# Residual steps through sums of logarithms and a polynomial in the tangent, and squared lengths summed on VectorE

## The chip, the cores and the metric

The kernel runs on all 8 cores of one Trainium2 chip. Each core runs the same program on its own inputs: it computes one batch entry's recurrent part in full and a quarter of that entry's 1024 rows (256 rows, two tiles of 128) after it. The cores exchange nothing. The metric is the device time of the slowest core, in microseconds (us), lower is better.

## The reference, cut to what matters

The kernel is a chain of four parts: an LSTM, a Mamba block, a transformer block in hyperbolic space, and a gated feed-forward part. The change touches the third part alone:

```python
def expmap0(v):
    n = _norm(v)
    return jnp.tanh(n) * v / n

def mobius_add(x, y):
    x2 = jnp.sum(x * x, -1, keepdims=True)
    y2 = jnp.sum(y * y, -1, keepdims=True)
    xy = jnp.sum(x * y, -1, keepdims=True)
    num = (1 + 2 * xy + y2) * x + (1 - x2) * y
    den = (1 + 2 * xy + x2 * y2).clip(EPS)
    return num / den
...
    attn_t = g_msa * logmap0(attn_out)
    x = mobius_add(residual, expmap0(attn_t))
...
    ff = plin(plin(xm, w_f1, b_f1), w_f2, b_f2)
    ff_t = g_mlp * logmap0(ff)
    return mobius_add(residual, expmap0(ff_t))
```

`plin(x, w, b)` is `expmap0(logmap0(x) @ w + b)`, and `logmap0(x)` scales x by the inverse hyperbolic tangent of its clipped length over its length. So the inner length of the feed-forward is a sum of squares over its 1024 hidden values per row.

## The kernel before, in words

The program is a chain of stages. Each stage is one block: every engine has its own list of instructions, engines meet only through semaphores, and all of them leave a block together and jump to the next. On SyncE (SP) each block begins by clearing the semaphores of the block before. The order of the work within a block is the written one. After the attention, four blocks run one after another on 256 rows, and then the gated feed-forward:

- `hyper_residual` with the tag r1_ (lines 2205 to 2293): ScalarE (ACT) squares the product `lin` (L2229), the gated product `w` (L2231) and the residual `x` (L2232). VectorE (DVE) forms `w` (L2255) and sums the squares over each row (L2258, L2261, L2268); GpSimd (POOL) multiplies x by w (L2249) and DVE sums that too (L2270). A row's factors are [128, 2] columns. ACT takes the logarithm and two exponentials for the factor `rho` of the logarithmic map (L2234, L2235), then logarithm, exponentials and tangent for the length after it (L2237 to L2241). Twelve DVE operations on columns (L2275 to L2286) make the factor `c1` of x, and three (L2272, L2287, L2288) the factor `c2` of w. ACT scales x by c1 (L2244), DVE adds c2 times w (L2291).
- `norm_modulate` (tag n2_): a layer norm with modulation, then the rows are turned by TensorE (PE).
- `feed_forward`: PE multiplies by the first weights in eight chunks of 128 hidden values (L2322), ACT adds the bias (L2344), DVE squares each chunk (L2357). Then for each of the two row tiles m, PE accumulates the second product over the eight chunks (L2329, `ps_fo`) and behind it the squared length, by eight products of a chunk's squares with a column of ones (L2334, `ps_n`). An fp32 product is two passes in the trace. When both tiles' lengths are there, DVE floors them (L2359), ACT takes logarithm and exponential (L2346, L2348), DVE caps the factor (L2361) and scales both second products into `lin` (L2365).
- `hyper_residual` with the tag r2_, the same code again. The profile drops digits, so both are `r_` there, and `c1` and `c2` are both `r_c`.

ACT holds one set of function tables at a time. The first line of the residual's ACT list asks for the set with logarithm and exponential (L2228), and the tangent (L2241) gets another set.

`chain` (L1353) makes a DVE or ACT operation wait for the end of the one before it by a semaphore of its own:

```python
def link(ins):
    count[0] += 1
    ins.then_inc(sem, 1)
    engine.wait_ge(sem, count[0])
```

Of the kernel before, what the change touches and what calls it, by code (L numbers as in the profile page):

```python
# [1352 lines left out]
def chain(engine, sem):  # L1353

    count = [0]
# [6 lines that stand above are left out]
    return link  # L1362
# [842 lines left out]
def hyper_residual(nc, sems, tag, x, lin, ada, gate, out):  # L2205

    with ExitStack() as stack:  # L2210
        s = Scope(nc, stack, sems)
        sq = s.sb(tag + "sq", [P, OT, D])
        sx = s.sb(tag + "sx", [P, OT, D])
        w, sw, xw = (s.sb(tag + n, [P, OT, D]) for n in ("wl", "sw", "xwl"))
        col = {n: s.sb(tag + n, [P, OT]) for n in "nl x2 w2 xw rho n rn th tau y2 xy num den c1 c2".split()}
        c = {n: t[:, :] for n, t in col.items()}
        link_v, link_a = s.sem(tag + "link_v"), s.sem(tag + "link_a")
        S = {n: s.sem(tag + n) for n in "sl nl rho sx x2 w sw n2 xw xws th c1 xc out".split()}
        with nc.Block() as block:

            @block.sync
            def _(sp):
                sems.clear_last(sp)

            @block.scalar
            def _(act):
                link = chain(act, link_a)
# [3 lines left out]
                nc.scalar.activation(sw[:, :, :], w[:, :, :], ACT.Square).then_inc(S["sw"], 1)  # L2231
                nc.scalar.activation(sx[:, :, :], x[:, :, :], ACT.Square).then_inc(S["sx"], 1)  # L2232
                act.wait_ge(S["nl"], 1)
                link(nc.scalar.activation(c["rho"], c["nl"], ACT.Ln))  # L2234
                nc.scalar.activation(c["rho"], c["rho"], ACT.Exp, scale=-0.5, bias=LN_A).then_inc(S["rho"], 1)  # L2235
                act.wait_ge(S["n2"], 1)
                link(nc.scalar.activation(c["th"], c["n"], ACT.Ln))  # L2237
                nc.scalar.activation(c["rn"], c["th"], ACT.Exp, scale=-0.5).then_inc(link_a, 1)
                nc.scalar.activation(c["n"], c["th"], ACT.Exp, scale=0.5).then_inc(link_a, 1)
                act.wait_ge(link_a, 4)  # L2240
                nc.scalar.activation(c["th"], c["n"], ACT.Tanh).then_inc(S["th"], 1)  # L2241
                act.wait_ge(S["c1"], 1)
                for i in range(OT):
                    nc.scalar.activation(sq[:, i, :], x[:, i, :], ACT.Copy, scale=col["c1"][:, i:i + 1]).then_inc(S["xc"], 1)  # L2244

            @block.gpsimd
            def _(pool):
                pool.wait_ge(S["w"], 1)
                nc.gpsimd.tensor_tensor(xw[:, :, :], x[:, :, :], w[:, :, :], ALU.mult).then_inc(S["xw"], 1)  # L2249

            @block.vector
            def _(dve):
                link = chain(dve, link_v)
# [8 lines left out]
                dve.wait_ge(S["rho"], 1)  # L2262
                link(V.tensor_scalar(c["rho"], c["rho"], 1.0, None, ALU.min))
                link(V.tensor_tensor(c["n"], c["rho"], c["rho"], ALU.mult))
                link(V.tensor_tensor(c["n"], c["n"], c["w2"], ALU.mult))
                V.tensor_scalar(c["n"], c["n"], EPS * EPS, None, ALU.max).then_inc(S["n2"], 1)
                dve.wait_ge(S["sx"], 1)
                V.tensor_reduce(c["x2"], sx[:, :, :], AX.X, ALU.add).then_inc(S["x2"], 1)  # L2268
                dve.wait_ge(S["xw"], 1)
                V.tensor_reduce(c["xw"], xw[:, :, :], AX.X, ALU.add).then_inc(S["xws"], 1)  # L2270
                dve.wait_ge(S["x2"], 1)
                link(V.tensor_scalar(c["c2"], c["x2"], -1.0, 1.0, ALU.mult, ALU.add))  # L2272
                dve.wait_ge(S["xws"], 1)
                dve.wait_ge(S["th"], 1)
                link(V.tensor_tensor(c["tau"], c["th"], c["rn"], ALU.mult))  # L2275
                link(V.tensor_tensor(c["tau"], c["tau"], c["rho"], ALU.mult))
                link(V.tensor_tensor(c["y2"], c["tau"], c["tau"], ALU.mult))
                link(V.tensor_tensor(c["xy"], c["tau"], c["xw"], ALU.mult))
                link(V.tensor_tensor(c["y2"], c["y2"], c["w2"], ALU.mult))
                link(V.tensor_scalar(c["xy"], c["xy"], 2.0, 1.0, ALU.mult, ALU.add))  # L2280
                link(V.tensor_tensor(c["den"], c["x2"], c["y2"], ALU.mult))
                link(V.tensor_tensor(c["den"], c["den"], c["xy"], ALU.add))
                link(V.tensor_scalar(c["den"], c["den"], EPS, None, ALU.max))
                link(V.reciprocal(c["den"], c["den"]))
                link(V.tensor_tensor(c["num"], c["xy"], c["y2"], ALU.add))
                V.tensor_tensor(c["c1"], c["num"], c["den"], ALU.mult).then_inc(S["c1"], 1)  # L2286
                link(V.tensor_tensor(c["c2"], c["c2"], c["tau"], ALU.mult))  # L2287
                link(V.tensor_tensor(c["c2"], c["c2"], c["den"], ALU.mult))  # L2288
                for i in range(OT):
                    dve.wait_ge(S["xc"], i + 1)  # L2290
                    V.scalar_tensor_tensor(out[:, i, :], w[:, i, :], col["c2"][:, i:i + 1], sq[:, i, :], ALU.mult,  # L2291
                                           ALU.add).then_inc(S["out"], 1)
                dve.wait_ge(S["out"], OT)


def feed_forward(nc, sems, w1, w2, b1, b2, vT, lin, w_landed):

    with ExitStack() as stack:
        s = Scope(nc, stack, sems)
        ones = s.sb("ones_f", [P, 1])  # L2300
        h = s.sb("h_f", [P, FC, OWN])
        sq = s.sb("sq_f", [P, FC, OWN])
# [5 lines left out]
        S = {n: s.sem("f_" + n) for n in "ones h h_in sq n out n2 ln r rmin lin".split()}  # L2308
        with nc.Block() as block:

            @block.sync
# [4 lines left out]
            def _(pe):  # L2316
# [21 lines left out]
            @block.scalar  # L2338
            def _(act):
# [367 lines left out]
```

## Time and profile before

| | |
|---|---|
| median of 3 runs | 771.89 us (768.78 to 772.45) |
| profiled execution | 773.58 us |
| span of its slowest core (core 5) | 771.7 us |
| spans of its 8 cores | 759.0 to 771.7 us |
| busy on core 5 | PE 594.1, DVE 546.1, ACT 430.0, POOL 270.1 us |
| block r1_ on core 5 | 644.6 to 655.4 us |
| block n2_ | 655.4 to 666.6 us |
| feed-forward block | 666.6 to 688.9 us |
| block r2_ | 688.9 to 699.9 us |
| gated feed-forward with the branch ahead of it | 699.9 to 771.7 us |

Times are us from the span's start, on core 5. In rows of the timeline the columns are start, duration, engine, line, operation, what it writes and reads, shapes, how many, and in brackets the idle time of that engine just before and what ended it. PEld is the weight load of TensorE. L numbers are lines of the kernel before.

### The profile page before, as it was taken

The page shows a single profiled execution, that of the slowest core. Times are in us where ns is not written, and L with a number is a line of the kernel's source. Part 1 is how long each engine was busy: PE and PEld are TensorE (multiplying, and loading weights), DVE is VectorE, ACT ScalarE, POOL GpSimd, SP SyncE. Part 2 cuts the span into 40 slices and gives each one's busy share as a digit, 9 for nine tenths or more (in the row PEclk, how much of TensorE's full clock was granted, in tenths as well). Part 3 has the DMA queues.
Part 4 walks back from the last instruction along what each step waited for, and adds up shares of the span by engine and source line. Part 5 has one row for each costly group of instructions (what it writes and reads, how often), then busy time and mean ns, then how long its engine had stood idle before and what let it go on. Part 6 is the DMA issues. An engine that isn't in the chain of part 4 may idle for free. (4 is left out here: it accounts for less than half of the span.)

```text
span 771.7 us, 16759 instructions; the slowest of 8 cores (759.0 to 771.7 us)
## 1 busy us (share of the span) xinstructions
PE 594.1 (77%) x6028; PEld 360.6 (47%) x6028; DVE 546.1 (71%) x1127; ACT 430.0 (56%) x1180; POOL 270.1 (35%) x287
## 2 busy tenths in 40 slices
PE   4977889999949868886857878767936972553998
PEld 2545578998843322332212443215523221352887
DVE  2976678888835769899896979998563675533733
ACT  1477777777743847665843536553557954432432
POOL 0400011111101179886975969891030000000432
PEclk9979799999979999997968989999875986585999
DMA  7420000000010000000000000000799000000000
GB/s 186 125 84 3 2 4 5 4 5 4 4 46 1 0 0 1 0 0 0 1 1 0 1 0 1 0 1 0 147 306 314 2 1 1 0 0 4 1 2 15
DMA packets 12928, 24.56 MB, mean 32 GB/s; under 512 B 3232, under 2 KB 7840, under 8 KB 12832
## 3 DMA queue, kind: packets, MB, share of 16 engines
q1 hardware_dynamic: 12832, 23.34, 10.6%
q8 instruction: 53, 0.87, 0.5%
q14 instruction: 43, 0.35, 0.1%
HBM read 23.07 MB, written 0.26 MB: 30 GB/s over the span
## 5 line engine op out<-in xcount | busy, mean ns | idle before, releaser
L1146 POOL TENSOR_TENSOR hc<-hh,cb 128x512 f32<-128x512 f32 x126 | 164.5, 1321 | 70.3 <-DVE hh L1292 59.0
L941 PE MATMUL ps_y<-hc,ident 128*128 128x512 f32 x256 | 145.0, 663 | 22.6 <-POOL hc L1146 21.0
L1052 ACT ACTIVATE ps_a<-dt,a_neg 128x512 f32<-128x512 f32 x128 | 87.0, 689 | 48.1 <-DVE hh L1292 47.6
L941 PEld LDWEIGHTS ps_y<-hc,ident 128*128 128x128 f32 x256 | 48.1, 206 | 92.5 <-POOL hc L1146 71.5
L1292 DVE TENSOR_TENSOR_SCAN hh<-ps_a,state,bx 128x512 f32<-128x512 f32 x64 | 77.8, 1264 | 3.4 <-ACT ps_a L1052 3.0
L1292 DVE TENSOR_TENSOR_SCAN hh<-ps_a,bx 128x512 f32<-128x512 f32 x64 | 74.8, 1205 | 7.2 <-ACT ps_a L1052 7.0
L474 POOL TENSOR_TENSOR hf<-og,tc 128x62 f32<-128x62 f32 (+2 forms) x66 | 21.0, 318 | 161.1 <-ACT tc L458 115.9
L1258 DVE TENSOR_TENSOR bx<-uu,ps_r 128x1536 f32<-128x1536 f32 x31 | 54.1, 1745 | 17.7 <-ACT b L1044 17.2
L376 PE MATMUL ps_o<-h,wq 128*128 128x32 f16 (+3 forms) x1216 | 48.5, 178 | 0.0
L1044 ACT ACTIVATE b<-ps_r 128x512 f32<-128x512 f32 x31 | 18.5, 596 | 50.0 <-PE ps_r L856 50.0
L409 PE MATMUL ps_if<-h,wq 128*128 128x64 f16 (+1 forms) x1024 | 41.0, 194 | 5.2 <-DVE h L504 1.1
L2462 PE MATMUL ps_gh<-g_in_bf,g_h 128*128 128x256 bf16 x384 | 42.1, 273 | 0.0
L458 ACT ACTIVATE tc<-gates 128x60 f32<-128x60 f32 (+3 forms) x112 | 28.6, 256 | 22.3 <-DVE gates L528 22.1
L376 PEld LDWEIGHTS ps_o<-h,wq 128*128 128x128 f16 x1216 | 40.5, 97 | 0.0
L1127 POOL TENSOR_TENSOR bx<-uu,b 128x512 f32<-128x512 f32 x31 | 39.3, 1269 | 3.1 <-PE ps_y L941 3.0
L207 PE MATMUL ps_in<-xT,wx 128*128 128x512 f32 x64 | 32.5, 654 | 10.1 <-DMA wx<-in_Wx 10.1
L523 DVE SCALAR_TENSOR_TENSOR prod<-gates 128x120 f32<-128x120 f32 (+3 forms) x112 | 32.4, 289 | 11.2 <-ACT gates L432 1.6
L2462 PEld LDWEIGHTS ps_gh<-g_in_bf,g_h 128*128 128x128 bf16 x384 | 37.6, 98 | 4.3
L2513 POOL TENSOR_TENSOR g_rest<-g_full,g_in_bf 128x256 f32<-128x256 f32 x24 | 19.8, 828 | 53.9 <-ACT g_in_bf L2492 25.6
L409 PEld LDWEIGHTS ps_if<-h,wq 128*128 128x128 f16 x1024 | 33.4, 98 | 10.5 <-DVE h L504 9.9
L496 DVE TENSOR_TENSOR h<-ps_o,tc 128x60 f16<-128x60 f32 (+3 forms) x112 | 24.8, 221 | 19.0 <-ACT tc L458 18.7
L866 PE MATMUL ps_r<-bc_parts,sel 128*128 128x512 bf16 x32 | 13.0, 407 | 27.4 <-DVE bx L1258 27.4
(439 smaller groups left out, 1422.2 us busy)
## 6 DMA issues: line engine op xcount, KB each, us to landing
g_h<-in_h1T SPq DMA_DIRECT2D x1, 4096.0 KB, 27.6
g_h<-in_h2T SPq DMA_DIRECT2D x1, 4096.0 KB, 38.6
w_f<-in_w_f SPq DMA_DIRECT2D x2, 1024.0 KB, 14.1
w_ada<-in_w_ada SPq DMA_DIRECT2D x1, 1536.0 KB, 7.2
xT<-in_xT SPq DMA_DIRECT2D x2, 512.0 KB, 9.8
wx<-in_Wx SPq DMA_DIRECT2D x2, 512.0 KB, 11.0
wh<-in_Wh SPq DMA_DIRECT2D x1, 1024.0 KB, 12.5
w_in<-in_w_in SPq DMA_DIRECT2D x1, 1024.0 KB, 8.8
```

The costliest lines, as they stand in the source:

```text
L207: last = nc.tensor.matmul(ps[:, i % RING, :], wx[:, k, g * P:(g + 1) * P], xT[:, k, tb * BANK:(tb + 1) * BANK], start=k == 0, stop=k == KD ...
L376: last = nc.tensor.matmul(out[:, q, own], wq[:, w, k, col:col + P], h16[:, u, k, v, seg], start=False, stop=k == KD - 1 and last_term, ski ...
L409: last = nc.tensor.matmul(exact[g][n][:, :, q, own], wq[:, w, k, col:col + P], h16[:, u, k, :, seg], start=False, stop=k == KD - 1 and w = ...
L458: nc.scalar.activation(tc[:, :, seg], gates[:, 1 - u, 3, :, seg], ACT.Tanh, scale=0.5).then_inc(X["tc"], 1)
L523: V.scalar_tensor_tensor(prod[:, :, :, seg], gates[:, u, 0:2, :, seg], 1.0, gates[:, u, 2:4, :, seg], ALU.add, ALU.mult).then_inc(X["prods ...
L941: nc.tensor.matmul(ps_y[:, c, :], ident[:, :], hc[:, c, :], start=False, stop=n == DS - 1, skip_group_check=True).then_inc(S["y"], 1)
L1052: nc.scalar.activation(ps_a[:, i % 2, :], dt[:, j, c, :], ACT.Exp, scale=a_neg[:, c, n:n + 1]).then_inc(S["ab"], 1)
L1127: nc.gpsimd.tensor_tensor(bx[:, r % 2, CI - 1, :], uu[:, j, CI - 1, :], b3[:, r % 2, :], ALU.mult).then_inc(S["bx3"], 1)
L1146: nc.gpsimd.tensor_tensor(hc[:, c, :], hh[:, r % 2, c, :], cb[:, r % 3, :], ALU.mult).then_inc(S["hc"], 1)
L1258: nc.vector.tensor_tensor(bx[:, r % 2, 0:CI - 1, :], uu[:, j, 0:CI - 1, :], ps_r[:, :].unsqueeze(1).broadcast_to([P, CI - 1, L]), ALU.mult ...
L1292: nc.vector.tensor_tensor_scan(hh[:, r % 2, c, :], ps_a[:, i % 2, :], bx[:, r % 2, c, :], state[:, n, c:c + 1] if j else 0.0, ALU.mult, AL ...
L2462: last = nc.tensor.matmul(ps_h[:, (layer * FC + c) % 3, 0:OWN], weight(w)[:, k, c * P:(c + 1) * P], chunk(layer * FC + k)[:, p, :], start= ...
```

## The change

The residual step works with logarithms of squared lengths. With `log` = ln of the squared length of lin and `log2` = ln of that of w, `rho2` = min(0, 2 ln A - log) is the logarithm of the squared factor, `log2` becomes max(rho2 + log2, 2 ln EPS), and `logq` = rho2 - log2. Two exponentials give q (the factor over the length) and n (the length), and the tangent th of n follows; exponential and tangent come from one set of tables, asked for behind the second logarithm. Numerator and denominator are one [128, 2, 2] polynomial, 1 + th (twice + th both), on `both` = (q^2 w2 x2, q^2 w2), made by three operations. The first request for a table set is gone. In the feed-forward DVE adds up the chunks' squares in `total` (two buffers in turn), and PE multiplies the sum by the column of ones once for each row tile, between the second product's first and second tile; the column's memset stands behind the first square.

```diff
-        S = {n: s.sem(tag + n) for n in "sl nl rho sx x2 w sw n2 xw xws th c1 xc out".split()}
+        S = {n: s.sem(tag + n) for n in "sl nl sums sx w sw xw logs log2 q n th twice free m both poly fraction c1 c2 xc out".split()}
...
-                act.preload_act_table_set("natural_log_exp_and_others")
-                nc.scalar.activation(sq[:, :, :], lin[:, :, :], ACT.Square).then_inc(S["sl"], 1)
+                A.activation(sq[:, :, :], lin[:, :, :], ACT.Square).then_inc(S["sl"], 1)
                 act.wait_ge(S["w"], 1)
...
                 act.wait_ge(S["nl"], 1)
...
+                A.activation(c["log"], c["nl"], ACT.Ln).then_inc(S["logs"], 1)
+                A.activation(sx[:, :, :], x[:, :, :], ACT.Square).then_inc(S["sx"], 1)
+                act.wait_ge(S["sums"], 1)
+                A.activation(c["log2"], c["w2"], ACT.Ln).then_inc(S["logs"], 1)
+                act.preload_act_table_set("exp_and_others")
+                act.wait_ge(S["log2"], 3)
+                A.activation(c["q"], c["logq"], ACT.Exp, scale=0.5).then_inc(S["q"], 1)
+                A.activation(c["n"], c["log2"], ACT.Exp, scale=0.5).then_inc(S["n"], 1)
+                act.wait_ge(S["n"], 1)
+                A.activation(c["th"], c["n"], ACT.Tanh).then_inc(S["th"], 1)
                 act.wait_ge(S["c1"], 1)
+                act.wait_ge(S["sl"], 1)
...
                 link(V.tensor_reduce(c["w2"], sw[:, :, :], AX.X, ALU.add))
...
+                V.tensor_scalar(c["w2"], c["w2"], SMALLEST, None, ALU.max).then_inc(S["sums"], 1)
+                dve.wait_ge(S["logs"], 1)
+                link(V.tensor_scalar(c["rho2"], c["log"], -1.0, 2 * LN_A, ALU.mult, ALU.add))
+                V.tensor_scalar(c["rho2"], c["rho2"], 0.0, None, ALU.min).then_inc(S["log2"], 1)
                 dve.wait_ge(S["sx"], 1)
+                V.tensor_reduce(c["x2"], sx[:, :, :], AX.X, ALU.add).then_inc(S["sums"], 1)
+                dve.wait_ge(S["logs"], 2)
+                dve.wait_ge(S["log2"], 1)
+                link(V.tensor_tensor(c["log2"], c["rho2"], c["log2"], ALU.add))
+                V.tensor_scalar(c["log2"], c["log2"], 2 * math.log(EPS), None, ALU.max).then_inc(S["log2"], 1)
+                dve.wait_ge(S["log2"], 2)
+                V.tensor_tensor(c["logq"], c["rho2"], c["log2"], ALU.subtract).then_inc(S["log2"], 1)
                 dve.wait_ge(S["xw"], 1)
+                V.tensor_reduce(c["xw"], xw[:, :, :], AX.X, ALU.add).then_inc(S["sums"], 1)
+                dve.wait_ge(S["sums"], 3)
+                V.tensor_scalar(c["free"], c["x2"], -1.0, 1.0, ALU.mult, ALU.add).then_inc(S["free"], 1)
+                dve.wait_ge(S["q"], 1)
...
-                    for c in range(FC):
-                        pe.wait_ge(S["sq"], c + 1)
-                        last = nc.tensor.matmul(ps_n[:, m:m + 1], sq[:, c, m * P:(m + 1) * P], ones[:, :],
-                                                start=c == 0, stop=c == FC - 1)
-                    last.then_inc(S["n"], 1)
+                    if m == 0:
+                        pe.wait_ge(S["total"], FC - 1)
+                        for t in range(OT):
+                            nc.tensor.matmul(ps_n[:, t:t + 1], total[:, (FC - 1) % 2, t * P:(t + 1) * P], ones[:, :],
+                                             start=True, stop=True).then_inc(S["n"], 1)
...
                 for c in range(FC):
                     dve.wait_ge(S["h_in"], c + 1)
-                    V.tensor_tensor(sq[:, c, :], h[:, c, :], h[:, c, :], ALU.mult).then_inc(S["sq"], 1)
+                    V.tensor_tensor(sq[:, c % 2, :] if c else total[:, 0, :], h[:, c, :], h[:, c, :], ALU.mult).then_inc(S["sq"], 1)
+                    if c == 0:
+                        V.memset(ones[:, :], 1.0).then_inc(S["ones"], 1)
+                    dve.wait_ge(S["sq"], c + 1)
+                    if c:
+                        if c > 1:
+                            dve.wait_ge(S["total"], c - 1)
+                        V.tensor_tensor(total[:, c % 2, :], total[:, (c - 1) % 2, :], sq[:, c % 2, :], ALU.add).then_inc(S["total"], 1)
```

The rest of the residual's DVE list is in the order below. ScalarE's list in block r1_ before, from the first square on (`r_rho`, `r_th`, `r_rn`, `r_n` are the columns of the map and the tangent, `r_c` is c1):

```order
L2228 ACT_TABLE_LOAD
L2229 ACTIVATE r_sq<-lin 128x512
L2231 ACTIVATE r_sw<-r_wl 128x512
L2232 ACTIVATE r_sx<-x_own 128x512
L2234 ACTIVATE r_rho<-r_nl 128x2
L2235 ACTIVATE r_rho<-r_rho 128x2
L2237 ACTIVATE r_th<-r_n 128x2
L2238 ACTIVATE r_rn<-r_th 128x2
L2239 ACTIVATE r_n<-r_th 128x2
L2241 ACT_TABLE_LOAD
L2241 ACTIVATE r_th<-r_n 128x2
L2244 ACTIVATE r_sq<-x_own,r_c 128x256 x2
```

The same list of the change (`r_log` is `log`, then `log2`):

```order
L2236 ACTIVATE r_sq<-lin 128x512
L2238 ACTIVATE r_sw<-r_wl 128x512
L2240 ACTIVATE r_log<-r_nl 128x2
L2241 ACTIVATE r_sx<-x_own 128x512
L2243 ACTIVATE r_log<-r_w 128x2
L2244 ACT_TABLE_LOAD
L2246 ACTIVATE r_q<-r_logq 128x2
L2247 ACTIVATE r_n<-r_log 128x2
L2249 ACTIVATE r_th<-r_n 128x2
L2253 ACTIVATE r_sq<-x_own,r_c 128x256 x2
```

The first table load is gone, the first logarithm stands ahead of the square of x, the remaining load stands behind both logarithms instead of behind all exponentials, and there are two exponentials for three. VectorE's list of the change in block r1_, from `twice` (the product of q and the sum of x times w) to c1 (`r_both` and `r_poly` are `both` and the polynomial, `r_free` is 1 - x2 times q, the first `r_c` c2); before, L2275 to L2286 stood here, twelve columns from `r_tau` to c1:

```order
L2289 SCALAR_TENSOR_TENSOR r_twice<-r_q,r_xw 128x2
L2291 TENSOR_TENSOR r_both<-r_both,r_w 128x2
L2293 TENSOR_TENSOR r_free<-r_free,r_q 128x2
L2295 TENSOR_TENSOR r_both<-r_both,r_x 128x2
L2298 TENSOR_TENSOR r_poly<-r_both,r_th 128x4
L2300 TENSOR_TENSOR r_c<-r_free,r_th 128x2
L2303 TENSOR_TENSOR r_poly<-r_poly,r_twice 128x4
L2305 TENSOR_TENSOR r_poly<-r_poly,r_th 128x4
L2307 TENSOR_SCALAR r_den<-r_poly 128x2
L2308 TENSOR_SCALAR r_num<-r_poly 128x2
L2309 RECIPROCAL r_den<-r_den 128x2
L2311 TENSOR_TENSOR r_c<-r_num,r_den 128x2
```

The products with q stand ahead of the first use of the tangent, and eight operations from that use on end in c1, for twelve before. TensorE's list of the feed-forward of the change, up to the jump to the next block, where each of the two products `ps_fo` had eight `ps_n<-ones_f,sq_f` behind it before:

```order
L2349 MATMUL ps_h<-vT,w_f 128x256 x16
L2356 MATMUL ps_fo<-w_f,h_f 128x256 x8
L2362 MATMUL ps_n<-ones_f,total_f 128x1 x2
L2356 MATMUL ps_fo<-w_f,h_f 128x256 x8
L2336 UNCONDITIONAL_BRANCH
```

Sixteen length products have become two, and none stands behind the last `ps_fo`.

## Rows read from the trace of the kernel before

**Rows 1.** Chain of waits: start, duration, what; its first piece.

```profile
699.91 5.40 issue
```

**Rows 2.** Busy time by stretch: length, then PE, PEld, DVE, ACT, POOL, granted clock, DMA.

```profile
644.60:655.40 10.80, 0.00 (x0) 0.00 (x0) 7.11 (x27) 6.17 (x13) 1.28 (x1) 0.64 0.01 2
...
676.00:686.70 10.70, 10.64 (x66) 9.70 (x64) 0.82 (x3) 0.48 (x1) 0.00 (x0) 1.00 0.00 0
```

**Rows 3.** Timeline of block r1_: start, duration, engine, line, operation, names, idle before.

```profile
644.61 1.28 ACT L2228 ACT_TABLE_LOAD   x1 [3.93 <-PEq L2107]
644.65 0.69 DVE L2255 TENSOR_TENSOR r_wl<-lin,ada 128x512 f32<-128x512 f32 x1 [0.54 <-PEq L2107]
...
645.91 0.63 ACT L2229 ACTIVATE r_sq<-lin 128x512 f32<-128x512 f32 x1
...
646.57 0.69 DVE L2258 TENSOR_REDUCE r_nl<-r_sq 128x2 f32<-128x512 f32 x1 [1.23 <-ACT r_sq L2229]
...
647.29 0.17 DVE L2259 TENSOR_SCALAR r_nl<-r_nl 128x2 f32<-128x2 f32 x1
647.37 0.68 DVE L2261 TENSOR_REDUCE r_w<-r_sw 128x2 f32<-128x512 f32 x1
647.49 0.20 ACT L2234 ACTIVATE r_rho<-r_nl 128x2 f32<-128x2 f32 x1
...
648.75 0.68 DVE L2268 TENSOR_REDUCE r_x<-r_sx 128x2 f32<-128x512 f32 x1
...
649.22 0.19 ACT L2239 ACTIVATE r_n<-r_th 128x2 f32<-128x2 f32 x1
649.35 0.68 DVE L2270 TENSOR_REDUCE r_xw<-r_xwl 128x2 f32<-128x512 f32 x1
649.42 1.28 ACT L2241 ACT_TABLE_LOAD   x1
...
650.72 0.20 ACT L2241 ACTIVATE r_th<-r_n 128x2 f32<-128x2 f32 x1
651.05 0.16 DVE L2275 TENSOR_TENSOR r_tau<-r_th,r_rn 128x2 f32<-128x2 f32 x1 [0.96 <-ACT r_th L2241]
651.25 0.16 DVE L2276 TENSOR_TENSOR r_tau<-r_tau,r_rho 128x2 f32<-128x2 f32 x1
...
653.23 0.16 DVE L2286 TENSOR_TENSOR r_c<-r_num,r_den 128x2 f32<-128x2 f32 x1
...
653.42 0.91 ACT L2244 ACTIVATE r_sq<-x_own,r_c 128x256 f32<-128x256 f32 x2 [2.50 <-DVE r_c L2286]
```

**Rows 4.** Timeline of the block ahead of r1_: a column operation on sixteen columns.

```profile
634.29 0.17 DVE L2180 TENSOR_TENSOR nh_o<-nh_o,rden 128x16 f32<-128x16 f32 x1
```

**Rows 5.** Timeline of block r2_: the second operation behind the tangent.

```profile
695.76 0.16 DVE L2276 TENSOR_TENSOR r_tau<-r_tau,r_rho 128x2 f32<-128x2 f32 x1 [0.25 <-DVE r_tau L2275]
```

**Rows 6.** Timeline of the feed-forward block, its second half.

```profile
676.11 3.62 PE L2329 MATMUL ps_fo<-w_f,h_f 128*128 128x256 f32 x16
676.31 0.48 ACT L2344 ACTIVATE h_f<-ps_h,b_f 128x256 f32<-128x256 f32 x1 [0.39 <-PE ps_h L2322]
676.82 0.43 DVE L2357 TENSOR_TENSOR sq_f<-h_f 128x256 f32<-128x256 f32 x1 [0.44 <-ACT h_f L2344]
679.35 1.97 PEld L2334 LDWEIGHTS ps_n<-ones_f,sq_f 128*128 128x128 f32 x16
...
681.26 3.70 PE L2329 MATMUL ps_fo<-w_f,h_f 128*128 128x256 f32 x16
...
684.80 1.84 PE L2334 MATMUL ps_n<-ones_f,sq_f 128*128 128x1 f32 x16
686.68 0.16 DVE L2359 TENSOR_SCALAR ff_n<-ps_n 128x2 f32<-128x2 f32 x1 [9.44 <-PE ps_n L2334]
...
687.55 0.88 DVE L2365 SCALAR_TENSOR_TENSOR lin<-ps_fo,ff_r,b_f 128x256 f32<-128x256 f32 x2
```

**Rows 7.** Timeline at the border from block r1_ to block n2_.

```profile
655.44 0.43 DVE L1559 BATCH_NORM_STATS2 n_stats<-x 128x6 f32<-128x256 f32 x1 [0.51 <-PEq L2219]
```

More of the change, by code:

```diff
@@ L1339 @@
 TINY = 1e-18
+SMALLEST = 1e-37
 H, HD, FF = 16, 16, 1024
@@ L2214, in hyper_residual, with on_both @@
         w, sw, xw = (s.sb(tag + n, [P, OT, D]) for n in ("wl", "sw", "xwl"))
-        col = {n: s.sb(tag + n, [P, OT]) for n in "nl x2 w2 xw rho n rn th tau y2 xy num den c1 c2".split()}
+        col = {n: s.sb(tag + n, [P, OT]) for n in "nl x2 w2 xw log rho2 logq log2 q n th twice free num den c1 c2".split()}
         c = {n: t[:, :] for n, t in col.items()}
-        link_v, link_a = s.sem(tag + "link_v"), s.sem(tag + "link_a")
-        S = {n: s.sem(tag + n) for n in "sl nl rho sx x2 w sw n2 xw xws th c1 xc out".split()}
+        both = s.sb(tag + "both", [P, 2, OT])
+        poly = s.sb(tag + "poly", [P, 2, OT])
+        S = {n: s.sem(tag + n) for n in "sl nl sums sx w sw xw logs log2 q n th twice free m both poly fraction c1 c2 xc out".split()}
+        chained = s.sem(tag + "chained")
+        def on_both(ap):
+            return ap.unsqueeze(1).broadcast_to([P, 2, OT])
         with nc.Block() as block:
@@ L2226, in _ @@
             def _(act):
-                link = chain(act, link_a)
-                act.preload_act_table_set("natural_log_exp_and_others")
-                nc.scalar.activation(sq[:, :, :], lin[:, :, :], ACT.Square).then_inc(S["sl"], 1)
+                A = nc.scalar
+                A.activation(sq[:, :, :], lin[:, :, :], ACT.Square).then_inc(S["sl"], 1)
                 act.wait_ge(S["w"], 1)
-                nc.scalar.activation(sw[:, :, :], w[:, :, :], ACT.Square).then_inc(S["sw"], 1)
-                nc.scalar.activation(sx[:, :, :], x[:, :, :], ACT.Square).then_inc(S["sx"], 1)
+                A.activation(sw[:, :, :], w[:, :, :], ACT.Square).then_inc(S["sw"], 1)
@@ L2233, in _ @@
                 act.wait_ge(S["nl"], 1)
[L2234 to L2239, printed above, removed]
@@ L2242, in _ @@
+                A.activation(c["q"], c["logq"], ACT.Exp, scale=0.5).then_inc(S["q"], 1)
+                A.activation(c["n"], c["log2"], ACT.Exp, scale=0.5).then_inc(S["n"], 1)
+                act.wait_ge(S["n"], 1)
+                A.activation(c["th"], c["n"], ACT.Tanh).then_inc(S["th"], 1)
                 act.wait_ge(S["c1"], 1)
+                act.wait_ge(S["sl"], 1)
                 for i in range(OT):
-                    nc.scalar.activation(sq[:, i, :], x[:, i, :], ACT.Copy, scale=col["c1"][:, i:i + 1]).then_inc(S["xc"], 1)
+                    A.activation(sq[:, i, :], x[:, i, :], ACT.Copy, scale=col["c1"][:, i:i + 1]).then_inc(S["xc"], 1)
@@ L2252, in _ @@
             def _(dve):
-                link = chain(dve, link_v)
+                link = chain(dve, chained)
                 V = nc.vector
@@ L2277, in _ @@
[L2277 to L2283, printed above, removed]
@@ new lines, in _ @@
+                dve.wait_ge(S["both"], 1)
+                V.tensor_tensor(both[:, 1, :], both[:, 1, :], c["w2"], ALU.mult).then_inc(S["both"], 1)
+                dve.wait_ge(S["free"], 1)
+                V.tensor_tensor(c["free"], c["free"], c["q"], ALU.mult).then_inc(S["free"], 1)
+                dve.wait_ge(S["both"], 2)
+                V.tensor_tensor(both[:, 0, :], both[:, 1, :], c["x2"], ALU.mult).then_inc(S["both"], 1)
+                dve.wait_ge(S["th"], 1)
+                dve.wait_ge(S["both"], 3)
@@ new lines, in _ @@
+                V.tensor_tensor(poly[:, :, :], both[:, :, :], on_both(c["th"]), ALU.mult).then_inc(S["poly"], 1)
+                dve.wait_ge(S["free"], 2)
+                V.tensor_tensor(c["c2"], c["free"], c["th"], ALU.mult).then_inc(S["c2"], 1)
+                dve.wait_ge(S["poly"], 1)
+                dve.wait_ge(S["twice"], 1)
+                V.tensor_tensor(poly[:, :, :], poly[:, :, :], on_both(c["twice"]), ALU.add).then_inc(S["poly"], 1)
+                dve.wait_ge(S["poly"], 2)
+                V.tensor_tensor(poly[:, :, :], poly[:, :, :], on_both(c["th"]), ALU.mult).then_inc(S["poly"], 1)
@@ L2286, in _ @@
+                dve.wait_ge(S["poly"], 3)
+                link(V.tensor_scalar(c["den"], poly[:, 0, :], 1.0, EPS, ALU.add, ALU.max))
+                V.tensor_scalar(c["num"], poly[:, 1, :], 1.0, None, ALU.add).then_inc(S["fraction"], 1)
+                V.reciprocal(c["den"], c["den"]).then_inc(S["fraction"], 1)
+                dve.wait_ge(S["fraction"], 2)
                 V.tensor_tensor(c["c1"], c["num"], c["den"], ALU.mult).then_inc(S["c1"], 1)
-                link(V.tensor_tensor(c["c2"], c["c2"], c["tau"], ALU.mult))
@@ L2288, in _ @@
-                link(V.tensor_tensor(c["c2"], c["c2"], c["den"], ALU.mult))
+                dve.wait_ge(S["c2"], 1)
+                V.tensor_tensor(c["c2"], c["c2"], c["den"], ALU.mult).then_inc(S["c2"], 1)
+                dve.wait_ge(S["c2"], 2)
                 for i in range(OT):
@@ L2307, in feed_forward @@
         ps_o = s.ps("ps_fo", [P, OT, BANK])
-        S = {n: s.sem("f_" + n) for n in "ones h h_in sq n out n2 ln r rmin lin".split()}
+        S = {n: s.sem("f_" + n) for n in "ones h h_in sq total n out n2 ln r rmin lin".split()}
         with nc.Block() as block:
@@ L2352, in _ @@
                 V = nc.vector
-                V.memset(ones[:, :], 1.0).then_inc(S["ones"], 1)
                 dve.wait_ge(w_landed, 16 * 4)
```

21 lines of the change are left out of this document (4 added, 17 removed).

## The prediction

> **What bounds the kernel now.** I read the chain of waits first. It goes back from the end only to the branch ahead of the gated feed-forward [rows 1], so for the four blocks before it I took busy time by stretch. In block r1_ no engine is busy all the time: PE does nothing, DVE 7.11 and ACT 6.17 of 10.8 us [rows 2]. Such a block is one chain of small steps from engine to engine, and all engines leave it together, so a step shortened on that chain moves everything behind it. In the feed-forward's second half PE is busy for 10.64 of 10.70 us at a granted clock of 1.00, the upper level of 2.4 GHz [rows 2]: there PE's list is the limit. Then I read the timeline of each block for what ends each wait. No core waits for another, so what one core gains, all gain.
>
> **Residual step, as it stands.** Everything starts at 644.65, when DVE makes w. ACT loads tables from 644.61, its first square comes at 645.91, right behind the load, and the sum of these squares at 646.57 had waited 1.23 us for ACT [rows 3]. So the first load is on the path. The second stands directly behind the last exponential (649.22 + 0.19 = 649.41, load at 649.42) and directly ahead of the tangent at 650.72; DVE has been idle for 0.96 us when it takes the tangent at 651.05 [rows 3]. So this one is on the path too. Twelve linked columns follow, a step every 0.20 us (651.05, 651.25), and ACT scales x from 653.42, which is 8.77 us after w began [rows 3].
>
> **Residual step, changed.** I lay the new order out with these durations, from the same 644.65.
> The first square runs 644.63 to 645.26. DVE is at w until 645.34, and its sums follow on large operations about 0.08 early, so the sum runs 645.30 to 645.99, not from 646.57. That is 1.27, the whole load of 1.28.
> Sum to first logarithm was 0.92 (646.57 to 647.49) [rows 3], so the logarithm comes at 646.22, the square of x behind it at 646.33 to 646.94. The sum for w2 follows its floor by the 0.08 of the rows: 646.10 to 646.78, with a linked floor to 646.99. The second logarithm is 647.02 to 647.22, and the load 647.24 to 648.52.
> Beside the load DVE does the two columns of rho2 (to 647.29), the sum of x squared (647.20 to 647.88), and the linked log2, its floor and logq, to 648.36. That is 0.16 before the load ends, so these cost nothing while the load covers them; later than that, they would delay the exponentials one for one.
> Exponentials at 648.54 and 648.65, tangent 648.88 to 649.08. DVE saw the old tangent 0.13 after its end (650.92 to 651.05), so 649.21.
> DVE is the later one now: the sum of x times w runs 648.28 to 648.96, `free` to 649.16, the columns with q from 649.08 to 649.64. The polynomial starts at 649.68. Behind it come its sum at 649.88, product at 650.08, denominator at 650.28, numerator 650.48, reciprocal 650.56, c1 650.77 to 650.93. ACT starts to scale x 0.03 later, at 650.96, for 653.42. **Gain 2.46**: 1.27 from the first load, 0.57 from fewer steps up to the tangent, 0.62 behind it. c2 is ready at 651.2, before the first scaled tile, so the tail is unchanged.
> Not seen in the trace: columns of [128, 4] with a repeated operand. The neighbours are 0.16 for two columns [rows 3] and 0.17 for sixteen [rows 4]; I take 0.16, and at most 0.03 more for three of them. Second waits ahead of one operation: the trace does not show their price alone; I take zero, as a linked column's 0.20 leaves 0.04 for everything between two [rows 3], and at most half of that, 0.02, for each of ten on the path, 0.2. If DVE's next four columns also slipped behind the tangent, 0.45 in all. So a residual step gives 2.0 to 2.5. Block r2_ has an extra stop of 0.25 between two linked columns [rows 5], where a link leaves 0.04; it stands there on cores 0, 3 and 6 too. I leave it in; if it goes, r2_ gives 2.7.
>
> **Feed-forward.** The sixteen passes of the first length product load weights for 1.97 us, so 0.123 each [rows 6]; four passes remain, 0.49. The second product starts at 681.26 - 1.48 = 679.78 and ends 3.70 later, at 683.48, instead of 684.96. The second length product (to 686.64) is gone, and the steps between it and the scaling of the output, 686.68 to 687.55 [rows 6], run beside the second product. So does the scaling of the first tile, half of 0.88. The second tile is scaled 0.04 after the end of the product, as DVE follows PE there now (686.64 to 686.68), until 683.96. Before, the pair ended at 688.43. **Gain 4.47.**
> What must hold is that the sum is ready when PE comes to it, at 679.7. Chunks come every 0.87 us at the end (idle 0.39 plus 0.48) and DVE is idle for 0.44 before its square of 0.43 [rows 6]. Square and addition with two links take 0.94, so DVE falls behind by 0.07 a chunk from the fourth on, 0.28 in all: last square 677.10, sum ready at 678.0. PE's cover is 1.7 us. Without it PE would wait and the whole 1.7 would have to be lost first. The memset behind the first square is done some 6 us before its column is used. If PE waits a little at the load of the sum, 0.4 are lost, so 4.0 to 4.5.
>
> **What lies around it.** SP clears 23 semaphores of a residual step for 16, in the block after it; no row shows it, but even at a link's 0.20 for each it is 1.4 us more inside a block of 11. The next block's table load was there before too. Nothing else moves.
>
> **Sum.** 2.46 + 2.46 + 4.47 = 9.4, bounds 8.0 to 9.7. Against the profiled execution's own time, 773.58, that is 764.2. It stands 1.7 above the median of the runs shown, 771.89; on the median it is **762.5**, by the bounds 762.2 to 763.9. A measurement of this kernel tells 0.5% from no change, 3.9 us.
>
> **Rivals.**
> *The residual steps give nothing.* DVE gets 17 rows more in the four blocks, most of them linked. If the columns of q and the polynomial took what the old twelve took, or the four sums in one queue held up the logarithms, only the feed-forward would count: 771.9 - 4.5 = 767.4. Against it: DVE was idle when the old sum and the old tangent came, 1.23 and 0.96 us [rows 3].
> *The feed-forward gives nothing.* DVE gets 15 large operations for 8; if the sum came so late that PE waited for 4 us, there would be 771.9 - 4.9 = 767.0. DVE would have to end at 684, against the 678.0 above.
> *A table load costs more than its row.* If a switch also emptied the engine for 1.4 us, two switches fewer would give 2.8 more: 759.7. The rows show the load start 0.01 behind the exponential and the tangent 0.02 behind the load [rows 3], so there is little for it. The Trainium skill, "ScalarE: Activation LUTs", section "What ACT_TABLE_LOAD costs", has this rule: a load of about 1283 ns and a drain of about 1380 ns for every switch. The trace agrees on the load, 1.28, and shows no drain here; by the page's price the sum would be 12.2.
> *Slower: the jumps wait for code.* Between blocks every engine jumps. Here that leaves DVE idle for 0.51 us [rows 7], but the jump into the branch costs 5.40 [rows 1]. If the longer lists put the three jumps from r1_ to r2_ out of what is at hand, each could cost 4.9 more: 771.9 - 9.4 + 14.7 = 777.2. It decides from 3.1 each on, where the gain is used up. Against it: the lists of ACT and PE get shorter, and the borders before are all about 0.5 for DVE. The Trainium skill, "Runtime: NRT & Kernel Launch", section "Instruction fetch mechanics", says that code is fetched ahead in sequence, in blocks of 256 instructions, and that a taken branch out of the loaded window waits for a fetch. The 5.40 agrees with that, the 0.51 shows short jumps that don't.
> *The change doesn't do what it says* is ruled out: the order has one table load per residual step and two length products.
>
> **How the numbers follow.** Forecast 0.80, residual nothing 0.07, feed-forward nothing 0.05, dearer load 0.04, slow jumps 0.04. The runs before spread from 768.78 to 772.45. The low end is the lowest of them less the largest sum, 768.8 - 9.7 = 759.1, put to 758.8, as three runs need not have shown the lowest; the high end, 767.4, takes in the two halves. Of the two halves, both just above 3.9 us, about half would measure as no change: 0.06, with 0.01 of the forecast 0.07. Slower 0.04, faster 0.89.
>
> **What would show it.** Right: x scaled about 6.3 us after w begins in both residual steps, one load in each ending about when DVE has logq; the tangent there before the polynomial starts; PE's second `ps_fo` 0.5 us behind its first and both followed by one scaling. Wrong: DVE idle before the exponentials or a gap in PE ahead of `ps_n`; borders over 1 us; less than 4 us from the feed-forward block.

## The result and the profile after

The changed kernel took 761.52 us in the median of 6 runs (757.45 to 782.7), the kernel before 770.14 in the median of its 6 runs (767.53 to 772.45). The ratio is 0.9887, 95% interval 0.9865 to 0.991, so about 8.7 us faster. In some executions the cores of one die or of both show a lower granted clock and the time is some per cent longer: so the run at 782.7, which is not in the ratio (the five others lie between 757.45 and 763.51, median 760.53), and most runs beside `e8_warm_close` and `e9_floors_again` below.

The page of the profile, busy time of each engine on the slowest core, core 7:

```profile
span 757.6 us, 16736 instructions; the slowest of 8 cores (751.8 to 757.6 us)
...
PE 588.9 (78%) x6000; PEld 357.7 (47%) x6000; DVE 549.5 (73%) x1138; ACT 427.2 (56%) x1176; POOL 270.4 (36%) x287
```

The slowest span fell by 14.1 us, but that is not the change: the slowest core before came to block r1_ at 644.65 [rows 3], this one at 640.49, and nothing ahead of that block was edited. So I compare from the first w of block r1_ to the end of the span, on all eight cores. The table has means over the eight cores of one profiled execution, with lowest and highest:

| stretch | before | after |
|---|---|---|
| residual step r1_, w to scaling of x | 8.77 | 6.80 |
| first w to first product of the feed-forward | 22.08 | 20.11 |
| that product to w of r2_ | 21.97 (21.79 to 22.56) | 18.42 (17.56 to 18.60) |
| residual step r2_, w to scaling of x | 8.99 | 6.81 |
| end of r2_ to the first turning behind the branch | 4.93 (4.31 to 5.89) | 4.71 (4.35 to 4.88) |
| from there to the end | 66.09 (65.20 to 66.89) | 65.55 (65.31 to 66.76) |
| first w to the end | 125.54 (123.86 to 127.05) | 117.09 (116.98 to 117.24) |

The difference is 8.45: 1.97 from r1_, 3.55 from the feed-forward, 2.18 from r2_, 0.22 and 0.54 from the branch and the gated feed-forward behind it. The timeline of block r1_ after, core 7:

```profile
640.47 0.63 ACT L2236 ACTIVATE r_sq<-lin 128x512 f32<-128x512 f32 x1 [4.32 <-PEq L2108]
640.49 0.69 DVE L2264 TENSOR_TENSOR r_wl<-lin,ada 128x512 f32<-128x512 f32 x1 [0.53 <-PEq L2108]
641.13 0.69 DVE L2267 TENSOR_REDUCE r_nl<-r_sq 128x2 f32<-128x512 f32 x1
...
641.26 1.26 POOL L2258 TENSOR_TENSOR r_xwl<-x_own,r_wl 128x512 f32<-128x512 f32 x1 [70.60 <-DVE r_wl L2264]
641.85 0.70 DVE L2268 TENSOR_SCALAR r_nl<-r_nl 128x2 f32<-128x2 f32 x1
...
642.59 0.20 ACT L2240 ACTIVATE r_log<-r_nl 128x2 f32<-128x2 f32 x1 [0.74 <-DVE r_nl L2268]
...
643.60 1.28 ACT L2244 ACT_TABLE_LOAD   x1
...
644.51 0.16 DVE L2282 TENSOR_TENSOR r_logq<-r_rho,r_log 128x2 f32<-128x2 f32 x1
...
644.89 0.20 ACT L2246 ACTIVATE r_q<-r_logq 128x2 f32<-128x2 f32 x1
...
645.22 0.20 ACT L2249 ACTIVATE r_th<-r_n 128x2 f32<-128x2 f32 x1
...
645.76 0.16 DVE L2295 TENSOR_TENSOR r_both<-r_both,r_x 128x2 f32<-128x2 f32 x1
646.03 0.16 DVE L2298 TENSOR_TENSOR r_poly<-r_both,r_th 128x4 f32<-128x4 f32 x1
...
647.09 0.16 DVE L2311 TENSOR_TENSOR r_c<-r_num,r_den 128x2 f32<-128x2 f32 x1
...
647.29 0.91 ACT L2253 ACTIVATE r_sq<-x_own,r_c 128x256 f32<-128x256 f32 x2 [1.86 <-DVE r_c L2311]
```

The sum of lin's squares starts 0.64 after w, for 1.92 before [rows 3]: the first load is gone in full, as forecast. But the floor behind it, an operation on two columns, takes 0.70 for 0.17 [rows 3]. It ends at 642.55, GpSimd's product of x and w at 642.52. In both residual steps of all eight cores it takes 0.70 to 0.74 and ends 0.02 to 0.03 after that product. Before, the product was over at 646.70, 0.59 ahead of the floor at 647.29 [rows 3]; its line there, core 5:

```profile
645.42 1.28 POOL L2249 TENSOR_TENSOR r_xwl<-x_own,r_wl 128x512 f32<-128x512 f32 x1 [73.13 <-DVE r_wl L2255]
```

All the rest stands as laid out: logq ends 0.21 before the load does, the polynomial starts 0.11 after the columns of q, and the [128, 4] columns take 0.16.

The timeline of the feed-forward's second half, core 7:

```profile
670.53 3.62 PE L2356 MATMUL ps_fo<-w_f,h_f 128*128 128x256 f32 x16
...
671.70 0.43 DVE L2390 TENSOR_TENSOR total_f<-total_f,sq_f 128x256 f32<-128x256 f32 x1
673.77 0.63 PEld L2362 LDWEIGHTS ps_n<-ones_f,total_f 128*128 128x128 f32 x4
673.98 0.50 PE L2362 MATMUL ps_n<-ones_f,total_f 128*128 128x1 f32 x4
...
674.35 3.70 PE L2356 MATMUL ps_fo<-w_f,h_f 128*128 128x256 f32 x16
674.52 0.16 DVE L2392 TENSOR_SCALAR ff_n<-ps_n 128x2 f32<-128x2 f32 x1 [2.40 <-PE ps_n L2362]
...
678.08 0.48 DVE L2398 SCALAR_TENSOR_TENSOR lin<-ps_fo,ff_r,b_f 128x256 f32<-128x256 f32 x1 [2.21 <-PE ps_fo L2356]
```

The sum is ready at 672.13, 1.8 us before PE uses it at 673.98. Only one scaling stands behind the last product. From the first `ps_fo` to the end of the scaling it is 8.03 us, for 12.32 before (676.11 to 688.43 [rows 6]): 4.29 gained. But the block's first half became longer: from its first product to the first `ps_fo` it took 9.83 us in the mean over the cores (9.94 on this one), and 9.13 before. The busy time by stretch shows why; the columns are as in [rows 2]. Core 7, whose block begins at 660.59, and its gated feed-forward, which begins at 692.29:

```profile
664.50:666.50 2.00, 2.00 (x6) 1.58 (x5) 0.85 (x2) 0.77 (x2) 0.00 (x0) 0.50 0.00 0
666.50:667.00 0.50, 0.50 (x3) 0.43 (x3) 0.41 (x1) 0.06 (x1) 0.00 (x0) 0.92 0.00 0
...
697.00:699.00 2.00, 2.00 (x19) 1.73 (x17) 0.48 (x1) 0.79 (x2) 0.00 (x0) 0.93 0.00 0
```

Core 5, where these begin at 660.14 and 690.34:

```profile
664.00:665.00 1.00, 1.00 (x5) 0.82 (x5) 0.45 (x2) 0.41 (x2) 0.00 (x0) 0.92 0.00 0
...
695.00:698.00 3.00, 3.00 (x16) 2.14 (x15) 0.48 (x1) 0.58 (x2) 0.00 (x0) 0.50 0.03 5
```

PE comes to both blocks at its lower level (0.50, 1.2 GHz) and the granted clock rises to the upper one (1.00) while it is busy. On core 5 it rises 4.0 us after the feed-forward's first product, on core 7 only after 6.0. In the gated feed-forward it is the other way round: by 5 us on core 7, after 8 on core 5. The two blocks together take nearly the same: 17.56 + 66.76 = 84.3 on core 5, 18.53 + 65.31 = 83.8 on core 7.

### The profile page after: what moved, and what is told of

It is laid out like the page before. It is cut to its first block and busy times, and to the rows that moved or that the text cites. A ratio compares the mean times of both kernels' runs of the same rounds, so it can differ in the third digit from the quotient of the medians.

```text
span 757.6 us, 16736 instructions; the slowest of 8 cores (751.8 to 757.6 us)
## 1 busy us (share of the span) xinstructions
PE 588.9 (78%) x6000; PEld 357.7 (47%) x6000; DVE 549.5 (73%) x1138; ACT 427.2 (56%) x1176; POOL 270.4 (36%) x287
## 5 line engine op out<-in xcount | busy, mean ns | idle before, releaser
L496 DVE TENSOR_TENSOR h<-ps_o,tc 128x60 f16<-128x60 f32 (+3 forms) x112 | 24.9, 222 | 18.9 <-ACT tc L458 18.7
```

## The experiments

### Each half alone

`e1_ff_only` is the changed kernel with the whole function `hyper_residual` of before, `e2_res_only` the one with the whole function `feed_forward` of before. A line of each, against the changed kernel:

```diff
-                link = chain(dve, chained)
+                link = chain(dve, link_v)
```

```diff
-        sq = s.sb("sq_f", [P, 2, OWN])
-        total = s.sb("total_f", [P, 2, OWN])
+        sq = s.sb("sq_f", [P, FC, OWN])
```

> The change's feed-forward with the residual step of before. Residual steps again 8.77 and 8.98 us from w to the scaling of x. From the first product of the feed-forward to the start of the next block the changed kernel took 18.5 us on seven cores and 17.6 on one, against 21.8 before, and TensorE's granted clock reached its upper level 6.0 us after the first product there, 4.0 to 4.3 us after it on most cores before. Theory (what TensorE did and how long it was idle ahead of the block sets that moment, and the shorter residual step moved it): 4.0 to 4.3 us here again, block 17.6 us, gain of the block 4.2. Rival (the moment drifts from run to run): a mix of 4 and 6 us over the cores, or 6 again. Time: 4.2 us below before by the theory, 3.3 by the rival.

> The change's residual step with the feed-forward of before. Residual steps 6.80 us each from w to the scaling of x, for 8.77 and 8.98. Theory (the shorter residual step moves the rise of TensorE's clock): upper level 6 us after the first product of the feed-forward on most cores, block 22.8 us against 21.8 before, so 1 us of the residual steps' 4.1 is given back. Rival (drift): block 21.8 on most cores. Time: 3.1 us below before by the theory, 4.1 by the rival.

`e1_ff_only` took 763.46 in the median of 6, ratio 0.9925 (0.9905 to 0.9945); `e2_res_only` 764.6, ratio 0.9938 (0.9916 to 0.996). From the first w to the end, means over the cores: 120.57 and 121.96, for 125.54 before. So 4.97 and 3.58, together 8.55, for 8.45 of the change: the halves add up. The theory about the clock came out on five cores of eight in either run and not on the other three. In `e1_ff_only` the level rose 4.0 to 4.2 us after the first product on five cores and after 4.8 to 5.6 on three, in `e2_res_only` after 6.0 to 6.1 on five and 3.4 to 3.9 on three. So the shorter residual step alone does not decide that moment.

### The first table load put back

```diff
                 A = nc.scalar
+                act.preload_act_table_set("natural_log_exp_and_others")
                 A.activation(sq[:, :, :], lin[:, :, :], ACT.Square).then_inc(S["sl"], 1)
```

> The changed kernel with the first table load of the residual step put back ahead of the first square. In the changed kernel the floor of lin's squared length (a two-column operation) takes 0.70 us and ends as GpSimd's product of x and w ends; before it took 0.17, after that product. Theory (the floor is held up by GpSimd's product, since the removed load put it beside it): with the load back the floor takes 0.17, and a residual step is longer by 1.27 - 0.53 = 0.74 only, 7.5 us from w to the scaling of x. Rival (the floor is slow for another reason, such as the new order of the waits): it stays at 0.70, and the step takes 8.07.

The timeline of block r1_ of `e3_load_back`, core 4, w from 637.90:

```profile
638.67 1.28 POOL L2259 TENSOR_TENSOR r_xwl<-x_own,r_wl 128x512 f32<-128x512 f32 x1 [70.92 <-DVE r_wl L2265]
...
640.54 0.17 DVE L2269 TENSOR_SCALAR r_nl<-r_nl 128x2 f32<-128x2 f32 x1
...
645.44 0.91 ACT L2254 ACTIVATE r_sq<-x_own,r_c 128x256 f32<-128x256 f32 x2 [1.86 <-DVE r_c L2312]
```

With the load, the floor comes 0.59 after GpSimd's product and takes 0.17 again; the step takes 7.53 to 7.54 on all cores and not 8.07. The floor's wait belongs to the product beside it. So of the 1.97 that a residual step gained, 1.24 come from logarithms and polynomial (8.77 to 7.53; the prediction's 0.57 and 0.62 make 1.19) and 0.73 from the load, whose 1.27 was in part paid back by the floor. The one time of this run, 760.02, lies among those of the change and says nothing of so little.

### The floors put into the logarithms

The floors become the logarithms' bias, x + 1e-14 for max(x, 1e-14) and the like.

```diff
-                link(V.tensor_reduce(c["nl"], sq[:, :, :], AX.X, ALU.add))
-                V.tensor_scalar(c["nl"], c["nl"], EPS * EPS, None, ALU.max).then_inc(S["nl"], 1)
+                V.tensor_reduce(c["nl"], sq[:, :, :], AX.X, ALU.add).then_inc(S["nl"], 1)
...
-                A.activation(c["log"], c["nl"], ACT.Ln).then_inc(S["logs"], 1)
+                A.activation(c["log"], c["nl"], ACT.Ln, bias=EPS * EPS).then_inc(S["logs"], 1)
...
```

The second floor and its logarithm are changed in the same way, with the bias SMALLEST.

> The changed kernel with both floors (of lin's squared length, of w's) taken out and added inside the logarithm as its bias. Theory (the floor held up by GpSimd's product is on the path): both logarithms come 0.5 to 0.75 us earlier, no two-column operation falls beside GpSimd's product, the table load follows, and a step takes 6.05 to 6.3 us for 6.80. Rival (VectorE's queue behind the load, not the floor, sets c1): 6.6 or more. Time against the changed kernel: 1 to 1.5 us less, if the rise of TensorE's clock does not move.

The timeline of block r1_ of `e4_floors_in_log`, core 2, w from 642.21:

```profile
642.99 1.28 POOL L2258 TENSOR_TENSOR r_xwl<-x_own,r_wl 128x512 f32<-128x512 f32 x1 [71.77 <-DVE r_wl L2264]
643.58 0.20 ACT L2240 ACTIVATE r_log<-r_nl 128x2 f32<-128x2 f32 x1
643.60 0.69 DVE L2269 TENSOR_REDUCE r_w<-r_sw 128x2 f32<-128x512 f32 x1
...
644.54 1.28 ACT L2244 ACT_TABLE_LOAD   x1
...
648.23 0.91 ACT L2253 ACTIVATE r_sq<-x_own,r_c 128x256 f32<-128x256 f32 x2 [1.87 <-DVE r_c L2309]
```

The logarithm starts 1.37 after w for 2.10, GpSimd's product still running: a sum over one input is not held up by it. The step takes 6.02, a little less than the 6.05 to 6.3 expected, and 0.78 less than the change's; the time is 758.5, ratio 0.9861 (0.9835 to 0.9886). Run again as `e11_floors` it took 761.21, ratio 0.9875 (0.985 to 0.99); a third time, as `e9_floors_again`, it took 777.17 and the kernel before 790.29 beside it, so of that run only the trace is read, with 6.01 to 6.03 again.

> e4_floors_in_log again, unchanged, on the chip of e8_warm_close: residual steps 6.02 us, 758 us.

> e4_floors_in_log again on the same chip: residual steps 6.02 us, from the first w to the end 115.4 us, 758 us.

### The length products behind the second product

```diff
-                    if m == 0:
+                    if m == OT - 1:
                         pe.wait_ge(S["total"], FC - 1)
```

> The changed kernel with the two length products behind the second tile's product instead of ahead of it. Theory (of the block's gain, about 2.9 come from the fewer length products and 1.3 from the steps behind the length running beside the second product): the block loses about 1.3 to 1.8 us, as the length product of 0.5, floor, logarithm, exponential, cap and two scalings come after the last large product again: 1.9 us from the end of the second product to the end of the scaling for 0.5 in the changed kernel, less the 0.5 that the second product starts earlier. Rival (the steps were never on the path, the fewer products are all): no difference.

The timeline of the feed-forward of `e7_length_last`, core 0:

```profile
667.96 7.07 PE L2356 MATMUL ps_fo<-w_f,h_f 128*128 128x256 f32 x32
...
674.86 0.50 PE L2362 MATMUL ps_n<-ones_f,total_f 128*128 128x1 f32 x4
675.40 0.16 DVE L2392 TENSOR_SCALAR ff_n<-ps_n 128x2 f32<-128x2 f32 x1 [5.85 <-PE ps_n L2362]
...
676.27 0.88 DVE L2398 SCALAR_TENSOR_TENSOR lin<-ps_fo,ff_r,b_f 128x256 f32<-128x256 f32 x2
```

Floor, logarithm, exponential, cap and both scalings stand behind the last product again. Cores whose clock rose at the same moment are compared: 19.68 us for 18.51 where it rose after 6.0, 18.64 for 17.56 where it rose after 3.9 and 4.0. So the place is worth 1.1 to 1.2, just under the 1.3 to 1.8 expected. The other 3.1 of the 4.24 that the block gained at equal clock are put down to the fewer products, by subtraction. One time, 759.82, lies among those of the change and says nothing of 1 us.

### TensorE kept busy ahead of the feed-forward

These build on `e4_floors_in_log`. The products on the identity are extra work; nothing reads them. `e5_warm`, in `norm_modulate`:

```diff
             def _(pe):
+                for _n in range(24):
+                    nc.tensor.matmul(ps[:, 1, 0:P], ident[:, :], ident[:, :], start=True, stop=True)
                 for i in range(tiles):
```

`e6_warm_both` adds 32 such products to block r2_, on a bank of their own:

```diff
...
+                @block.tensor
+                def _(pe):
+                    for _n in range(32):
+                        nc.tensor.matmul(warm[:, 0:P], ident[:, :], ident[:, :], start=True, stop=True)
```

`e8_warm_close` and `e10_warm_close` are one kernel, against `e5_warm`:

```diff
-                for _n in range(24):
+                for _n in range(30):
...
                     if i % 2:
                         last.then_inc(S["t"], 1)
+                for _n in range(4):
+                    nc.tensor.matmul(ps[:, 1, 0:P], ident[:, :], ident[:, :], start=True, stop=True)
```

> e4_floors_in_log with 24 products of 128 columns on the identity (results unused) put on TensorE at the start of block n2_, ahead of its turning of the rows, where TensorE was idle. Theory (the feed-forward's first half is slow because TensorE comes to it at its lower level): TensorE is at the upper level from the first product of the feed-forward on, that block takes 2 us less than the 17.5 us it took where the level rose earliest, 15.5 to 16, and the time falls by 2 us against e4_floors_in_log. Rival (the level falls again in the 2 us between the products on the identity and the block): 17.5 to 18.2 as before, no gain; second rival: the products run beyond the point where the rows are ready and delay block n2_ by up to 1 us.

> e5_warm with 32 more such products in block r2_, where TensorE was idle too. Theory: TensorE is busy for some 7 us of r2_, but the 4.3 to 5 us of the branch follow with nothing for it, and before it fell back within 2 to 4 us of its last product; so the gated feed-forward still begins at the lower level and takes 65.3 to 66.9 us from its first product, no gain against e5_warm. Rival (the level holds across the branch): 63 us or less, 2.5 us gained.

> e5_warm with 30 products on the identity for 24, and four more behind the turning of the rows, so that the two idle stretches of TensorE ahead of the feed-forward (1.40 us ahead of the turning, 0.94 ahead of the block) nearly close. In e5_warm the granted clock fell from 1.00 to 0.50 within the first 0.3 us of the block on most cores and the block took 17.51 us; on the one core of e6_warm_both where it stayed at 1.00 the same block took 15.83. Theory (those idle stretches let it fall): 15.8 us on all cores, and the block before it no longer than 0.3 us more. Time against e9_floors_again: 1.7 us less, unless the gated feed-forward then begins at the lower level for longer, 66.7 us on all cores for the mean of 66.2 in e4_floors_in_log: then 1.2 less. Rival (it falls for another reason): 17.5 us.

> e8_warm_close again, unchanged, since the run of the kernel before beside it stood at 790 us and six of its cores at a granted clock below 0.88: the feed-forward block at 15.8 us on all cores (theory), as on cores 6 and 7 there, or at 17.5 us on most (rival); against e11_floors 1.2 to 1.7 us less in time, or nothing if the gated feed-forward takes back what the feed-forward gains.

Busy time by stretch of `e5_warm`, core 0, whose feed-forward begins at 655.32:

```profile
654.40:655.30 0.90, 0.00 (x0) 0.02 (x1) 0.00 (x0) 0.62 (x2) 0.00 (x0) 1.00 0.00 0
655.30:656.00 0.70, 0.69 (x2) 0.61 (x3) 0.00 (x0) 0.70 (x1) 0.00 (x0) 0.64 0.00 0
656.00:656.50 0.50, 0.50 (x2) 0.38 (x2) 0.00 (x0) 0.50 (x1) 0.00 (x0) 0.50 0.00 0
```

The clock was at the upper level when the block began and fell in its first 0.3 us; the block took 17.51 on all cores, and the time was 758.53, ratio 0.9867 (0.9842 to 0.9893): nothing gained. The products did not delay the block ahead either: from the first w to the first product of the feed-forward it took 19.08 us, for 19.33 in `e4_floors_in_log`. `e6_warm_both` took 757.77, ratio 0.9854 (0.9831 to 0.9878). Its feed-forward took 17.51 on seven cores, but 15.83 on core 5, where the level held; there the first of the two idle stretches was 0.74 us long, for 1.3 to 1.4 on the other cores. Its gated feed-forward took 65.2 to 66.8; on all cores the granted clock had fallen to 0.50 some 1.8 to 2.5 us before the first turning behind the branch, so across the branch the level did not hold. `e8_warm_close` took 778.54, and the kernel before 790.29 beside it. On six of its cores the granted clock was 0.81 through the whole block, which took 18.9 us; on the two others it was 1.00, and the block took 15.83. Run again as `e10_warm_close`, here core 2:

```profile
656.71 7.14 PE L2351 MATMUL ps_h<-vT,w_f 128*128 128x256 f32 x32 [0.30 <-PEq L1516]
```

```profile
656.70:658.00 1.30, 1.29 (x6) 1.17 (x7) 0.00 (x0) 1.29 (x2) 0.00 (x0) 1.00 0.02 6
```

Core 1, whose block begins at 661.17:

```profile
661.20:668.30 7.10, 7.10 (x33) 6.27 (x34) 4.81 (x13) 4.53 (x8) 0.00 (x0) 1.00 0.01 3
668.40:677.70 9.30, 8.81 (x36) 7.17 (x34) 2.54 (x8) 0.83 (x3) 0.00 (x0) 0.81 0.00 0
```

With the idle stretches all but closed, PE stays at 1.00 through the first product, which takes 7.14 us, and the block takes 15.8 on six cores. On cores 1 and 0 the granted clock went to 0.81 after 7.2 and 11.0 us, and the block took 17.4 and 16.6; to the lower level, 0.50, it fell on none. The time was 759.2, ratio 0.9836 (0.9812 to 0.986), beside 761.21 of `e11_floors` on the same chip, and 113.50 from the first w to the end for 115.23. The gated feed-forward takes none of it back (65.94 for 66.05). Its ratio is the lowest of all versions, 1.6% below the kernel before, and below the change's 0.9887. The interval overlaps that of `e11_floors` a little, so the 1.7 us of the fill-in work rest on the trace more than on the times.

## Why the prediction was right, step by step

The time came out 1.0 us below the forecast, in the likeliest case and on its grounds. That it came so close is in part luck: more runs had brought the median of before from 771.89 down to 770.14, while the gain was less than the sum of 9.4, 8.7 by the ratio and 8.45 by the traces. One sign named for being wrong did show: the feed-forward block gave less than 4 us (3.55). The terms were not all of the right size:

- **The first load is on the path: right**, 1.27 of 1.27 at the sum of squares.
- **Logarithms and polynomial: right**, 1.24 for 1.19; the part from the tangent to the scaling of x fell from 2.70 (650.72 to 653.42 [rows 3]) to 2.07 (645.22 to 647.29), 0.63 for the forecast 0.62. The second load covers the sums of logarithms, with 0.21 to spare for 0.16, and DVE's columns of q are the later ones, not the tangent.
- **"Sum to first logarithm was 0.92, so the logarithm comes at 646.22": wrong**, 1.46. I moved the floor to an earlier time and did not look at what runs there. GpSimd's product of x and w does, and the floor came to its end only with it: 0.53 in each step. That is why a step gave 1.97 and not 2.46, just under the lower bound of 2.0. `e3_load_back` and `e4_floors_in_log` show it from both sides: with the floor out of the product's way, and with no floor at all. The Trainium skill, "SBUF — State Buffer", section "SBUF: two separate sides", has the rule: some VectorE operations and GpSimd's use one pair of ports, which one of the two holds for a whole instruction. The trace agrees: the floor ended 0.03 after the product, while a sum over one input ran beside it in its usual 0.69.
- **r2_'s stop of 0.25 [rows 5]: left in, but it went**; r2_ gave 2.18. In `e1_ff_only`, where the code of the step is as before, it is gone as well, but w came 0.35 later behind the last scaling; in `e4_floors_in_log` w came 0.26 later there. What these stops are, and whether they are one and the same, no run shows.
- **Feed-forward 4.47: 4.24 at equal clock** (21.80 to 17.56, cores whose level rose after 4.0 us). 0.15 is at the length products: they load weights for 0.63 where I took a quarter of 1.97; single scalings take 0.48 where I took half of 0.88. What I did not see is the clock: it rose 1.4 us later in the mean (5.8 for 4.3), which makes 3.55 of the 4.24, 0.69 less. The gated feed-forward gave 0.54 back, where it rose 1.2 us earlier. "Nothing else moves" was thus wrong in these two places, and the second made up for most of the first.
- **The rivals.** Neither half gives nothing (4.97 and 3.58 alone). DVE got 11 instructions more in the four blocks, not the 17 of the prediction (27 to 29 in each residual step, 13 to 20 in the feed-forward). The load's row, 1.28, is its price. Jumps between blocks stayed at 0.5 us and the branch at 4.4 to 4.9.

What stays open is what decides the moment at which the level rises: it came after 3.2 to 6.1 us in runs whose feed-forward had the same first products. Most cores with the same time from the first w to the feed-forward's first product had the same moment: after 5.9 to 6.1 us on 17 of 24 cores where that time was 20.11 us (the change, `e2_res_only`, `e7_length_last`), 5.3 to 5.4 on all eight where it was 20.84 (`e3_load_back`), 4.0 to 4.2 on 11 of 16 where it was 22.08 (before, `e1_ff_only`). On the other cores with the same time it came up to 2.6 us earlier or 1.6 later, so that time alone does not settle it.

## What to carry to other kernels

When a change lets a small operation run earlier, read what the other engines do at the new time, not only what they did at the old one: here a 0.17 us operation on two columns waited out a GpSimd product, and 0.53 of the 1.27 us of a removed table load was lost. A step in a short chain is best removed, not moved: floors as a bias of the next function cost nothing here (the logarithm's row is 0.20 either way) and gave 0.78 for each step. Where TensorE goes from idle to busy blocks and its granted clock rises on the way, compare blocks only between cores whose clock rose at the same moment.

## What the runs showed that I had not expected

TensorE's upper level was lost over idle stretches of 1.3 to 1.4 and 0.94 us with a short turning of rows between them (on eight cores of `e5_warm` and seven of `e6_warm_both`). It held over 0.74 and 0.94 us on the one core left, and in `e10_warm_close`, where fill-in work left 0.30 us, it held through the whole block on six cores and went to 0.81, not to 0.50, on two. Held, it made the feed-forward block 1.6 to 1.7 us shorter than the earliest rises did (15.83 for 17.41 to 17.51). Of the time that a late rise costs in one block, a good part came back in the next busy one, 30 us later, where it rose early: on the eight cores of the changed kernel the sum from the first w to the end differs by only 0.26 us, though the feed-forward alone differs by 1.0. That is no rule: in `e3_load_back` the level rose late in both, after 5.3 to 5.4 and after 7.3 to 7.9 us.
